# A top-k search on two engines: one halving moved from VectorE's coarse search to ScalarE's fine one

## The chip, the cores and the metric

The kernel runs on one core of a Trainium2 chip. Five engines work from their own instruction queues and meet at semaphores: TensorE (PE in the profile, its weight loads PEld), VectorE (DVE), ScalarE (ACT), GpSimd (POOL) and SyncE (SP), which issues transfers. The metric is the device time of one execution in microseconds. Before the change it is 3453.22 us, the median of three runs (3450.95 to 3453.6).

## The reference

The program is a stack of four gated blocks on x of shape (8, 256, 512): attention-like mixing and a feed-forward part in turn, each added to x. The change lies in the third feed-forward part, which keeps only the largest tenth of its hidden values:

```python
z = x_flat @ ternary_quant(W_syn).T + b_syn        # (rows, 512) @ (512, 2048)
k = max(1, int(N * (1.0 - TARGET_SPARSITY)))       # N = 2048, so k = 204
topv, _ = jax.lax.top_k(z, k)
thresh = topv[:, -1:]
hidden = jnp.where(z >= thresh, jax.nn.relu(z), 0.0)
out = hidden @ ternary_quant(W_out).T + b_out
return layernorm(x + out, gamma, beta)
```

So each of the 2048 rows of x needs the value of its 204th largest hidden element.

## The kernel before

**Tiles.** One of the 8 batches is 256 rows, two tiles (t_ = 0, 1) of 128 rows. A tile's hidden values z5 are 128 partitions x 2048 floats. Three buffers hold z of three batches.

**The search.** The threshold of each row is found by halving an interval. A step counts the elements at or above a middle value and keeps the half that holds the 204th. This is done in two parts, on two engines.

The coarse part works on keys: whole numbers in 16 bits, from 0 to LEVELS, that DVE makes from z (`keys`, line 2204). `COARSE = 14` steps halve the range of the keys. In a step DVE compares both tiles with the middle (`compare`, line 2183, one instruction a tile, written as bf16 zeros and ones), PE adds the 2048 columns of a tile up into 128 by 16 matmuls with an identity (`fold`, line 2074, 32 matmuls a step), and DVE sums these up, tests the count and moves the middle (`narrow`, lines 2188, 2190, 2192). After the last step `hand_over` (lines 2196 to 2201) turns the key found into the lower end of an interval of z, writes its halves, and raises `top5_ready`.

The fine part works on z itself. `FINE = 13` steps: ACT counts by an activation with the sign function and an accumulator (`compare`, line 2149, one instruction a tile and step), and POOL moves the lower end by three small instructions of one column (`narrow`, lines 2014, 2016 and 2018; in the last step 2020 in place of 2018, which raises `low5_found`). ACT's compare of a step waits for POOL's narrowing of the step before on that tile; its first compare of a batch waits for `top5_ready` and for the `low5_found` of the batch before on that tile.

**The periods.** The stage is a pipeline over the batches. In period p (from -1 to 8) DVE searches coarsely in batch p, ACT and POOL finely in batch p - 1, and the rest of the work goes in pieces between the steps k: PE's matmuls of batch p + 1 (`synapse`, line 1955) and DVE's writing of its z (`drain5`, line 1964), its maxima and keys; for batch p - 2 DVE's `select` (line 2209, z kept where it is above the threshold; waits for `low5_found`; in steps 0 and 1), PE's transposes of it (`turn`, line 2085), ACT's copy of their high half (`high`, line 2155, in steps 1 to 8) and DVE's low half (`low`, line 2215), PE's second product (`out`, line 2095), and then DVE's y sum and normalisation; for batch p + 2 the normalised x: PE's transposes (`turn_x`, line 2104, steps 11 and 12), ACT's high half (`x_high`, line 2160, steps 11 and 12) and DVE's low half (`x_low`, line 2238, steps 12 and 13). POOL has a last addition in three parts (`finish`, lines 2039, 2041, 2043), the residual (2025, 2028) and roots (2032, 2033).

**What sets the order.** Each engine's order is written out by hand: every engine has a loop over p and in it a loop over the steps, with the pieces at fixed steps. An engine runs its instructions strictly in that order. Before the change DVE's and PE's loops over the steps count to COARSE and ACT's and POOL's to FINE. The last step (k = 13) of DVE holds the compares, then `x_low` of the second tile, `keys` of the second tile, the y sum of the second tile and the y scale of the first, and then `narrow`; the hand-over comes after the loop:

```python
                    if live(p):
                        narrow(p, k)
                dc.settle()
                if live(p):
                    hand_over(p)
            select(B - 1, 0)
```

`dc.settle()` waits until DVE's counted instructions are written. In period 8 there is no coarse search any more: DVE prepares weights of the next stage in between, and when the fine search of batch 7 is done its selects, transposes and second product follow, alone.

## Time and profile before

| | us |
|---|---|
| median of three runs | 3453.22 |
| the profiled execution, its own time | 3452.0 |
| its span, first to last instruction | 3450.2 |
| DVE busy in the span | 2560.4 (74%) |
| PE busy in the span | 2955.7 (86%) |
| ACT busy in the span | 1631.6 (47%) |
| POOL busy in the span | 935.2 (27%) |

The stage of this change lies between about 1430 and 2090 us of the span. Its periods 3 to 6 take 72.8 us each; period 0 begins at 1439.8, period 1 at 1507.0, period 2 at 1571.6, period 4 at 1713.6, period 5 at 1786.4, period 7 at 1932.2 and period 8 at 1994.8 (DVE's first compare of each, in period 8 its first other work). Busy shares over the span average over stages of quite different make, so the stretches below are read by themselves. A time in a row is the start in us from the span's start, then the duration. Where an engine's instruction starts before the one ahead of it has ended, the two overlap in the engine's pipeline.

### The profile page before, as it was taken

How to read it: one execution, taken by the hardware profiler on the slowest of the kernel's cores; microseconds unless marked ns; L12 is line 12 of the kernel's file. 1: busy time of each engine (PE TensorE's matmuls, PEld its weight loads, DVE VectorE, ACT ScalarE, POOL GpSimd, SP SyncE). 2: the span in 40 equal slices, each digit the busy share in tenths (PEclk: the TensorE clock that was granted, in tenths of full speed). 3: DMA queues.
4: the chain of work that ended last, by engine and by line, in shares of the span. 5: the costliest groups of instructions: out<-in, count | busy, mean ns of one | idle time of the engine just before them, and what ended most of it. 6: DMA issues, size and time to landing. Idle time of an engine off the chain costs nothing.

```text
span 3450.2 us, 50534 instructions
## 1 busy us (share of the span) xinstructions
PE 2955.7 (86%) x18610; PEld 1722.6 (50%) x18610; DVE 2560.4 (74%) x4641; ACT 1631.6 (47%) x2565; POOL 935.2 (27%) x1309
## 2 busy tenths in 40 slices
PE   4999898884688888678788757999999999988998
PEld 2344566663344444456566533454555455544665
DVE  5699669999766667688888877777777777766333
ACT  3000144444345555158778874444454444454443
POOL 2566100000300000035666675222222222211000
PEclk7999999997899999899999978999999999999999
DMA  7233121211211011110000031000000000021000
GB/s 266 86 91 85 41 62 56 62 56 67 57 31 27 23 26 47 59 31 8 1 2 1 1 100 55 1 7 7 1 7 7 1 7 7 1 65 37 13 18 18
DMA packets 52647, 132.55 MB, mean 38 GB/s; under 512 B 6417, under 2 KB 19537, under 8 KB 51153
## 3 DMA queue, kind: packets, MB, share of 16 engines
q1 hardware_dynamic: 43216, 96.11, 9.2%
q10 hardware_dynamic: 9216, 33.56, 3.2%
q8 instruction: 138, 2.26, 0.3%
q14 instruction: 77, 0.62, 0.1%
HBM read 119.03 MB, written 4.19 MB: 36 GB/s over the span
## 4 chain that ended last, share of the span: by engine, by line
PE 50%; DVE 27%; issue 12%; ACT 8%; POOL 3%; DMA 1%; DVEq 0%; SPq 0%; POOLq 0%; ACTq 0%
PE psum L1106 10%; PE psum L517 8%; PE psum L2074 4%; PE psum L2604 3%; PE psum L2563 3%; PE psum L668 3%; DVE area_c L2183 2%; PE psum L2588 2%; PE psum L2573 2%; ACT area_g L2149 2%; PE psum L1955 2%; DVE area_a L1713 2%; PE psum L1361 2%; PE psum L1342 2%; DVE xn L2861 1%
## 5 line engine op out<-in xcount | busy, mean ns | idle before, releaser
L2149 ACT ACTIVATE area_g<-area_a 128x2048 bf16<-128x2048 f32 x156 | 310.7, 1995 | 53.8 <-DVE area_a L2201 33.4
L2074 PE MATMUL psum<-area_c,ident_bf 128*128 128x128 bf16 x3584 | 247.9, 234 | 102.0 <-DVE area_c L2183 102.0
L172 POOL TENSOR_TENSOR rstd<-mean_var,eps_col 128x2 f32<-128x2 f32 x65 | 21.3, 327 | 1047.5 <-DVE mean_var L590 564.4
L2074 PEld LDWEIGHTS psum<-area_c,ident_bf 128*128 128x128 bf16 x3584 | 230.6, 106 | 131.0 <-DVE area_c L2183 124.1
L517 PE MATMUL psum<-area_b,area_g 128*128 128x512 f32 x640 | 278.5, 598 | 4.5 <-DVE x_stream L455 3.0
L2563 PE MATMUL psum<-area_b,stage 128*128 128x512 f32 (+1 forms) x512 | 237.6, 546 | 0.0
L668 PE MATMUL psum<-xT_high,area_a 128*128 128x256 f16 x1024 | 234.8, 278 | 1.4 <-DVE xT_low L605 1.4
L668 PE MATMUL psum<-xT_low,area_a 128*128 128x256 f16 x1024 | 234.4, 278 | 0.0
L2854 DVE TENSOR_REDUCE small<-psum 128x1 f32<-128x384 f32 (+1 forms) x256 | 158.0, 617 | 71.9 <-PE psum L2564 71.1
L2715 ACT ACTIVATE xn<-psum,small 128x384 f32<-128x384 f32 (+1 forms) x256 | 163.5, 639 | 96.0 <-DVE small L2854 95.8
L2480 POOL TENSOR_TENSOR small<-small,half_pow 128x4 f32<-128x4 f32 x96 | 131.7, 1372 | 273.7 <-DVE small L2801 273.7
L517 PEld LDWEIGHTS psum<-area_b,area_g 128*128 128x128 f32 x640 | 122.7, 192 | 159.6 <-issue 154.1
L426 POOL TENSOR_TENSOR area_b<-area_b,area_c 128x512 f32 x128 | 167.5, 1339 | 107.4 <-PE psum L517 106.0
L2588 PE MATMUL psum<-area_g,area_a 128*128 128x512 f16 x672 | 166.2, 380 | 29.4 <-DVE area_g L2867 24.3
L2014 POOL TENSOR_SCALAR area_a<-area_a 128x1 f32<-128x1 f32 x208 | 128.8, 619 | 204.0 <-ACT area_g L2149 195.8
L2724 ACT ACTIVATE area_g<-psum 128x384 f16<-128x384 f32 (+1 forms) x256 | 139.2, 544 | 93.2 <-PE psum L2573 91.4
L1106 PE MATMUL psum<-area_c,xT_high 128*128 128x512 f16 x512 | 178.6, 390 | 0.0
L2472 POOL TENSOR_TENSOR stage<-area_g 128x256 f32<-128x256 f32 x79 | 58.6, 742 | 440.9 <-ACT area_g L2697 311.7
L1713 DVE TENSOR_REDUCE area_a<-psum 128x2 bf16<-128x512 f32 x256 | 163.4, 681 | 16.0 <-PE psum L1320 15.7
L2860 DVE RECIPROCAL small<-small 128x1 f32<-128x1 f32 x256 | 41.6, 163 | 167.9 <-ACT xn L2715 165.0
L2573 PE MATMUL psum<-ident,xn 128*128 128x128 f32 x896 | 145.7, 280 | 19.8 <-DVE xn L2861 19.0
L600 ACT ACTIVATE xT_high<-psum 128x512 f16<-128x512 f32 x18 | 10.5, 581 | 318.3 <-PE psum L581 318.3
(412 smaller groups left out, 7641.8 us busy)
## 6 DMA issues: line engine op xcount, KB each, us to landing
stage<-in_w ACTq DMA_DIRECT2D x24, 512.0 KB, 4.5
stage<-in_w SPq DMA_DIRECT2D x24, 512.0 KB, 3.6
area_g<-in_toeplitz SPq DMA_DIRECT2D x32, 256.0 KB, 2.6
area_b<-in_ctxT SPq DMA_DIRECT2D x15, 512.0 KB, 4.0
area_b<-area_b SPq DMA_DIRECT2D x24, 256.0 KB, 3.7
stage<-in_ctxT SPq DMA_DIRECT2D x9, 512.0 KB, 4.0
x_stream<-in_x SPq DMA_DIRECT2D x4, 1024.0 KB, 8.9
area_c<-in_ctxT SPq DMA_DIRECT2D x4, 1024.0 KB, 15.4
```

What stands on the lines that cost most here:

```text
L426: nc.gpsimd.tensor_tensor(kv[:, par, k, :].rearrange("p (b j i) -> p b j i", b=B, i=HW), vT[:, k, :, cols].unsqueeze(2).broadcast_to([P, B ...
L517: last = nc.tensor.matmul(psum[:, 4 * par + m, :], toep[:, par, (m - k) * P:(m - k + 1) * P], kv[:, par, k, :], start=(k == 0), stop=(k == m))
L668: last = nc.tensor.matmul(out, w[:, k, m * P:(m + 1) * P], xt[:, b % 2, k, :], start=(k == 0 and n == 0), stop=(k == KD - 1 and n == 1))
L1106: r = nc.tensor.matmul(out, u, v, start=(first and n == 0), stop=(last_ and n == 2))
L1713: nc.vector.tensor_reduce(max4[:, st % 2, 4 * u + 2 * n:4 * u + 2 * n + 2], src, AX.X, ALU.max, negate=True).then_inc(sig("max4_ready"), 1)
L2074: last = nc.tensor.matmul(psum[:, 1, t_ * P:(t_ + 1) * P], identb[:, :], above5[:, t_, c * P:(c + 1) * P], start=(c == 0), stop=(c == KE - 1))
L2149: nc.scalar.activation(junk5[t_], z5[b % 3][:, t_, :], ACT.Sign, bias=fine5[:, par, t_:t_ + 1], scale=-1.0, accum_out=signs5[:, t_:t_ + 1] ...
L2563: nc.tensor.matmul(psum[:, 2 + n % 2, 0:nk], qT6[:, u % 2, h, :], kT6[:, b % 2, 0:nk // P, g, :], start=True, stop=False)
L2573: last = nc.tensor.transpose(psum[:, 4 + n % 2, k * P:(k + 1) * P], p6[:, n % 2, k * P:(k + 1) * P], ident[:, :])
L2588: last = nc.tensor.matmul(psum[:, 6, :], v6[:, b % 2, k, vp, g * P:(g + 1) * P], pT6[:, pp, k, :], start=(vp + pp + k == 0), stop=(pp == 1 ...
L2715: nc.scalar.activation(p6[:, n % 2, 0:nk], psum[:, 2 + n % 2, 0:nk], ACT.Exp, bias=nmax6[:, n % 2:n % 2 + 1], scale=-1.0, accum_out=sum6[: ...
L2854: nc.vector.tensor_reduce(nmax6[:, n % 2:n % 2 + 1], psum[:, 2 + n % 2, 0:nk], AX.X, ALU.min).then_inc(sig("nmax6_ready"), 1)
```

## The change

Three numbers change, and one place. The coarse search has 13 steps in place of 14, so the keys run to 2^13 - 1 and the interval that is handed over is twice as wide; the fine search has 14 in place of 13. The loops over the steps of DVE and PE still count to 14 (STEPS5), so that the pieces keep their steps, but the 14th holds no compare, no fold and no narrowing. And the hand-over moves from behind the loop to the narrowing of the 13th step, ahead of the pieces of the 14th.

```diff
-        COARSE, FINE = 14, 13
+        COARSE, FINE, STEPS5 = 13, 14, 14
...
-                for k in range(COARSE):
-                    if live(p):
+                for k in range(STEPS5):
+                    if live(p) and k < COARSE:
                         for t_ in range(TT):
                             fold(p, k, t_)
...
-                for k in range(COARSE):
-                    if live(p):
+                for k in range(STEPS5):
+                    if live(p) and k < COARSE:
                         for t_ in range(TT):
                             compare(p, t_)
...
-                    if live(p):
+                    if live(p) and k < COARSE:
                         narrow(p, k)
+                    if live(p) and k == COARSE - 1:
+                        hand_over(p)
                 dc.settle()
-                if live(p):
-                    hand_over(p)
```

DVE's order at the end of a full period (rows that both have, with - those that go and + those that come; area_a holds the small columns, area_c the compares' result). The first piece is step 12's narrowing and what follows:

```order
 L2188 TENSOR_REDUCE area_a<-psum 128x2
 L2190 TENSOR_SCALAR area_a<-area_a 128x2
-L2192 SCALAR_TENSOR_TENSOR area_a<-area_a 128x2
-L2183 TENSOR_SCALAR area_c<-area_g,area_a 128x2048 x2
+L2196 SCALAR_TENSOR_TENSOR area_a<-area_a 128x2
+L2197 MEMSET area_a 128x2
+L2199 TENSOR_SCALAR area_a<-area_a 128x14 x2
+L2200 TENSOR_TENSOR area_a<-area_a 128x2
+L2201 TENSOR_TENSOR area_a<-area_a 128x2
 L2238 SCALAR_TENSOR_TENSOR xT_low<-psum,xT_high 128x4x128
 L2204 TENSOR_SCALAR area_c<-area_a 128x2048
```

The hand-over takes the place of the 14th step's two compares and stands ahead of the x and key pieces. The second piece is the end of the same period, behind the y sum:

```order
 L2249 BN_AGGR area_a<-area_a 128x2
 L2253 TENSOR_SCALAR area_g<-area_g,area_a 128x512
-L2188 TENSOR_REDUCE area_a<-psum 128x2
-L2190 TENSOR_SCALAR area_a<-area_a 128x2
-L2196 SCALAR_TENSOR_TENSOR area_a<-area_a 128x2
-L2197 MEMSET area_a 128x2
-L2199 TENSOR_SCALAR area_a<-area_a 128x13 x2
-L2200 TENSOR_TENSOR area_a<-area_a 128x2
-L2201 TENSOR_TENSOR area_a<-area_a 128x2
 L2183 TENSOR_SCALAR area_c<-area_c,area_a 128x2048 x2
 L2209 SCALAR_TENSOR_TENSOR area_b<-area_b,area_a 128x2048
```

The next period's compares and its first select now follow the y scale at once. ACT's order at the same place, between one batch's fine search and the next:

```order
 L2149 ACTIVATE area_g,area_a<-area_a 128x2048 x2
 L2160 ACTIVATE xT_high<-psum 128x4x128
+L2149 ACTIVATE area_g,area_a<-area_a 128x2048 x2
 L2149 ACTIVATE area_g,area_a<-area_b,area_a 128x2048 x4
 L2155 ACTIVATE area_c<-psum,scalars 128x512
```

Two compares more stand behind the high half of x and ahead of the next batch's first four. On POOL one more narrowing for each tile stands at the end of each period, ahead of the root of the second tile (lines 2032, 2033) and of the next batch's first narrowing.

## Rows read from the trace of the kernel before

**Rows 1.** Busy time by window: us, each engine's busy us (count), clock, DMA.

```profile
1713.60:1786.40 72.80, 61.19 (x616) 44.85 (x616) 64.58 (x120) 58.17 (x62) 45.89 (x94) 0.92 0.01 1
1932.20:1994.80 62.60, 47.59 (x544) 36.89 (x544) 48.28 (x94) 56.71 (x60) 46.33 (x92) 0.92 0.02 5
```

**Rows 2.** The same view, within period 4: PE, PEld, DVE, ACT, POOL, clock.

```profile
1713.60:1718.90 5.30, 3.59 (x32) 3.33 (x32) 4.45 (x7) 4.96 (x5) 2.56 (x7) 0.50 0.00 0
1732.20:1775.70 43.50, 43.48 (x428) 30.27 (x428) 37.01 (x69) 38.81 (x42) 29.95 (x65) 1.00 0.01 2
```

**Rows 3.** DVE's timeline, start and end of period 4: start, us, instruction, [idle].

```profile
1714.93 2.34 DVE L2209 SCALAR_TENSOR_TENSOR area_b<-area_b,area_a 128x2048 f32<-128x2048 f32 x1
...
1718.92 2.46 DVE L2183 TENSOR_SCALAR area_c<-area_c,area_a 128x2048 bf16<-128x2048 uint16 x2
...
1779.39 0.17 DVE L2190 TENSOR_SCALAR area_a<-area_a 128x2 f32<-128x2 f32 x1
...
1779.79 1.42 DVE L2183 TENSOR_SCALAR area_c<-area_c,area_a 128x2048 bf16<-128x2048 uint16 x2
1781.14 0.68 DVE L2238 SCALAR_TENSOR_TENSOR xT_low<-psum,xT_high 128x512 f16<-128x512 f32 x1
...
1784.53 0.52 DVE L2253 TENSOR_SCALAR area_g<-area_g,area_a 128x512 f32<-128x512 f32 x1
...
1785.41 0.17 DVE L2190 TENSOR_SCALAR area_a<-area_a 128x2 f32<-128x2 f32 x1
...
1786.43 1.41 DVE L2183 TENSOR_SCALAR area_c<-area_g,area_a 128x2048 bf16<-128x2048 uint16 x2
```

**Rows 4.** ACT's timeline, period 4: first and last copy, last compares, next batch.

```profile
1724.53 0.69 ACT L2155 ACTIVATE area_c<-psum,scalars 128x512 f16<-128x512 f32 x1 [2.42 <-PE psum L2085]
...
1760.18 0.67 ACT L2155 ACTIVATE area_c<-psum,scalars 128x512 f16<-128x512 f32 x1
...
1776.22 1.99 ACT L2149 ACTIVATE area_g<-area_a 128x2048 bf16<-128x2048 f32 x1
...
1780.19 0.58 ACT L2160 ACTIVATE xT_high<-psum 128x512 f16<-128x512 f32 x1
1786.55 2.00 ACT L2149 ACTIVATE area_g<-area_a 128x2048 bf16<-128x2048 f32 x1 [5.78 <-DVE area_a L2201]
```

**Rows 5.** POOL's timeline, period 4: the finish at its start, a narrowing at its end.

```profile
1718.89 1.26 POOL L2039 TENSOR_TENSOR area_g<-area_g,area_a 128x512 f32<-128x512 f32 x1
...
1778.40 0.80 POOL L2014 TENSOR_SCALAR area_a<-area_a 128x1 f32<-128x1 f32 x1 [3.07 <-ACT area_g L2149]
```

**Rows 6.** POOL's timeline, period 4: the first narrowing.

```profile
1715.92 1.53 POOL L2014 TENSOR_SCALAR area_a<-area_a 128x1 f32<-128x1 f32 x1 [3.01 <-ACT area_g L2149]
```

**Rows 7.** Timelines at the ends of periods 0 and 1, and period 2's first copy.

```profile
1500.85 0.17 DVE L2190 TENSOR_SCALAR area_a<-area_a 128x2 f32<-128x2 f32 x1
...
1506.97 1.41 DVE L2183 TENSOR_SCALAR area_c<-area_g,area_a 128x2048 bf16<-128x2048 uint16 x2
...
1507.78 2.94 PE L2074 MATMUL psum<-area_c,ident_bf 128*128 128x128 bf16 x32 [2.31 <-DVE area_c L2183]
...
1565.31 0.17 DVE L2190 TENSOR_SCALAR area_a<-area_a 128x2 f32<-128x2 f32 x1
...
1571.63 1.41 DVE L2183 TENSOR_SCALAR area_c<-area_c,area_a 128x2048 bf16<-128x2048 uint16 x2
...
1581.85 0.67 ACT L2155 ACTIVATE area_c<-psum,scalars 128x512 f16<-128x512 f32 x1
```

**Rows 8.** Timelines of ACT, POOL and DVE, end of period 7 to the end.

```profile
1989.92 1.99 ACT L2149 ACTIVATE area_g<-area_a 128x2048 bf16<-128x2048 f32 x1
...
1994.96 2.00 ACT L2149 ACTIVATE area_g<-area_a 128x2048 bf16<-128x2048 f32 x1 [2.96 <-DVE area_a L2201]
...
2062.54 1.99 ACT L2149 ACTIVATE area_g<-area_a 128x2048 bf16<-128x2048 f32 x1
...
1996.45 1.33 POOL L350 TENSOR_TENSOR scalars<-scalars,half_pow 128x6 f32<-128x6 f32 x1 [2.30 <-DVE scalars L315]
...
2063.74 2.35 DVE L2209 SCALAR_TENSOR_TENSOR area_a<-area_a 128x2048 f32<-128x2048 f32 x1 [0.93 <-POOL area_a L2020]
```

## The prediction, made before the changed kernel was run

> **What bounds the kernel now.** I read three views, in this order. First the busy table by period of the top-k stage: in a full period of 72.8 us DVE is busy for 64.6, PE for 61.2, ACT for 58.2, and in the last coarse period (from 1932.2) ACT leads with 56.7 of 62.6 [rows 1]. No engine bounds a period alone, so the second view cuts one period up: from 1732.2 to 1775.7 PE is busy 43.48 of 43.50 us at a granted clock of 1.00 (2.4 GHz), while the first 5.3 us go at 0.50 (1.2 GHz) and there one fold pair takes 3.59 us [rows 2]. So the middle is PE's, and the ends are DVE's: there PE waits for compares. Third, the timelines of DVE, ACT and POOL at a period's end and start. At the end ACT has finished its 26 compares and sits idle for 5.78 us until DVE hands over the next interval [rows 3, 4]. After the last coarse period there is no coarse search beside it any more; ACT's compares go on to 2064.5 and the selects of the last batch follow at once [rows 8]. That stretch is a chain of ACT and POOL, and it ends the stage.
>
> **The change at a full boundary (after periods 2 to 6).** DVE loses its 14th step: two compares, started at 1779.79 and done with at 1781.14 (1.35 us), and one fold sum with its two small instructions (about 0.85), 2.2 us in all; PE loses one fold pair there, in a stretch where it waits anyway. The hand-over, 1.02 us from the last threshold test at 1785.41 to the next compare at 1786.43, now follows the test at 1779.39 and ends at 1780.41 [rows 3]. Next on DVE stands the low half of x, which needs ACT's high half; that starts at 1780.19 and takes 0.58 [rows 4], so DVE starts at 1780.82 instead of 1781.14: 0.4 us of the 2.2 become a new wait. Queued behind it are the keys, the y sum and the y scale, 3.39 us to the last one's start and 0.52 for it [rows 3]. The next period begins at 1781.14 - 0.32 + 3.39 + 0.52 = 1784.73 instead of 1786.43: **1.7 us saved, five times, 8.5 us**. Bounds: 1.4, were the wait 0.7 long, and 2.2 with none.
>
> **The two light boundaries.** After periods 0 and 1 no y work stands in the 14th step, and the narrowing waits for its fold. From the test to the next compare it is 6.12 us (1500.85 to 1506.97) and 6.32 us (1565.31 to 1571.63) [rows 7]. What stays is the hand-over (1.02), the low half and the keys (about 0.6 + 1.3, by their places in the full period's order) and a wait for the keys to be written: 2.95. **Saved 3.2 and 3.4 us.** Against it: the first fold pair of period 1 took 2.94 us because PE had just been working on the removed fold; from a longer idle I give it the 3.59 of the cold stretch [rows 2, 7]: **0.6 us back** (0 to 1.5).
>
> **What ACT and POOL get.** ACT's period ends at 1780.19 + 0.49 with its high half; two compares of 1.98 follow, so the second starts at 1782.67 and ACT is free at 1784.65, 0.1 us before DVE's new period: the 5.78 us idle covers them. POOL takes up a compare 2.18 us after it starts (1776.22 to 1778.40) [rows 4, 5], so POOL's last narrowing would start at 1784.85, just behind DVE's first compare. That matters. A POOL instruction that meets DVE's select takes 1.53 us, to that select's end (1714.93 + 2.34), against 0.80 in another place; and a compare pair that meets POOL's 1.26 us finish takes 2.46 against 1.42 [rows 3, 5, 6]. So POOL's three small instructions wait through compares and select and finish some 4.1 us into the period, and the second compare of ACT's next batch needs them (it started at 2.0). Queued behind on POOL are the y root and the first narrowing of the new batch; these meet the next pair and the next select, which end near 9.2. Then ACT's third compare starts at 9.4 and its first copy of the hidden rows at 13.4 instead of 10.9 (1724.53 - 1713.60).
>
> Who pays for 2.5 us? In a full period nobody: the eight copies run 35.65 us now (to 1760.18) with waits for PE in between; without waits 7 x (2 x 1.99 + 0.57) = 31.9, and the last copy comes at 45.3 instead of 46.6 [rows 4]. The finish moves out of the first compare pair, which gives back about 0.8 (1.04 less a small brush): **0.8 us saved in each of periods 3 to 6, 3.2 us**, with bounds of +1.2 (a later collision gone too, then PE and ACT hold) and -1.0 (one more pair hit). In period 2 there is no finish, and the first copy comes at 10.2 [rows 7]; the new 13 stay, since ACT has few waits to give up: **1.7 us lost** (0 to 2.6). In period 7 ACT is the bound, so **2.5 us lost** (0 to 2.5).
>
> **The end.** In period 7 ACT's last compare starts at 1989.92; two more put it free at 1995.9, and the last batch starts then instead of at 1994.96: **0.9 lost**. POOL's 1.33 us of scale work for the next weights (1996.45), for which DVE waits, and the first narrowings now stand behind one more narrowing and a y root: **0.6 lost** (0 to 2). The last batch has two more compares with nothing beside them: 2 x 1.99 = **4.0 lost**, certain, since the select follows them [rows 8].
>
> Sum: 3.2 + 3.4 + 8.5 + 3.2 - 0.6 - 1.7 - 2.5 - 0.9 - 0.6 - 4.0 = 8.0 us saved. The profiled execution took 3452.0 (span 3450.2); 1.2 below the median 3453.2 and inside the three runs. 3452.0 - 8.0 = **3444 us**. The initial extra memset for the 14th factor and one more column in two small DVE products cost nothing that shows.
>
> The Trainium skill (Perfetto Trace Analysis, Optimizing Scalar/DVE Operations) says that an operation in a DVE performance mode is faster there, but that offloading to Scalar may make sense if DVE is saturated. Read by that alone, DVE's 2.2 us times eight boundaries would give an estimate of 17.6 us saved, 3434. The trace agrees with its first half (0.7 us a compare on DVE, 1.99 on ACT) and has DVE busy at 89%, not at 100, in a full period.
>
> **Rivals.**
> A, *POOL gets in first.* Its last narrowing misses DVE's first compare by 0.1 to 0.2 us only. If it comes ahead, nothing is late for ACT: periods 2 and 7 lose no 1.7 and 2.5. With the finish still moved and 1.2 per period it is 6.6 - 0.6 + 8.5 + 4.8 - 5.5 = 13.8, 3438. For it: the margin. Against: the order 1784.73 before 1784.85 is tied to the same ACT instruction on both sides.
> The Trainium skill (SBUF — State Buffer, SBUF: two separate sides) states that whichever of DVE and GpSimd starts first gets the shared pair for the whole instruction and the other blocks; the trace agrees with the 1.53 and the 2.46 us.
> B, *nothing to measure.* One more DVE block (a select of 2.3 us) in POOL's way each period: the first copy at 15.7, the last at 47.6, 1.0 behind before. Periods 3 to 6 then lose 1.0 each inside instead of saving 0.8, period 2 loses 4.0, period 7 4.8: 6.6 - 0.6 + 8.5 - 4.0 - 4.0 - 4.8 - 5.5 = -3.8, about 3456. For it: POOL's queue is strictly in order. Against: by 9.2 DVE waits for a fold and leaves a gap.
> C, *slower: ACT becomes the bound.* Two such blocks: first copy at 18, last at 50, 3.4 behind before, against 1.7 of the boundary. It decides from a first copy later than about 16.4. Then 6.0 + 8.5 - 13.6 - 6.3 - 7.1 - 5.5 = -18.0, 3470. For it: ACT has to do 4 us more in each period, in a period that is meant to get shorter. Against: ACT has 1.3 us of room and the order on POOL has just one gap to miss.
> D, *the change does not shorten DVE's stretch*, since the pieces of step 14 were waiting for something else: 3452. Nothing in the rows shows such a wait.
>
> **How the numbers follow.** Forecast (3439 to 3449) 0.50; A 0.15; B 0.24; C 0.08; D 0.03. Range 3435 to 3456: it takes in A and most of B and leaves C. A measurement of this kernel tells 0.2% (6.9 us) from no change, so the bounds are 3446.3 and 3460.1. Of the forecast 0.38 lies below the first; with A and 0.02 of B faster has 0.55. Slower has C and 0.01 of B: 0.09. Same 0.36.
>
> **What would show it.** In a full period: the next first compare 69.5 to 71.5 us after the last, the hand-over about 4.3 us ahead of it, a wait of about 0.4 before the low half, POOL's last narrowing at 1.5 to 4 us and ACT's first copy at 13 to 14 us after the period's start, the first compare pair back at 1.4 to 1.6. In period 7 the first copy 2.5 us later. In the last stretch two more compares ahead of the select. I am wrong if the first copy stays at 10.9 (A), comes after 16 (C), or if the boundary saves under 1.4.

## The result, and the profile after

The changed kernel took 3439.76 us (median of 6 runs, 3438.49 to 3440.71) beside 3452.3 of the kernel before (6 runs, 3450.95 to 3455.85). The ratio is 0.996, 95% interval 0.995 to 0.997: 12.5 us faster, where 8.0 were forecast (3444, range 3435 to 3456). A second measurement, beside the experiments, gave 3439.27 and 0.9956 (0.9943 to 0.997). The profiled executions have spans of 3450.2 and 3438.0 us. The stage itself, from DVE's first compare to the first select of the last batch, went from 623.91 to 610.42 us, 13.5 less; the stages around it, which are the same in both kernels, came out 1.3 longer in this pair of profiles.

The stage splits where its rows repeat. A period runs from DVE's first compare to the next period's; inside it I cut at the fourth and the thirteenth fold sum (L2188). All numbers are differences of starts in DVE's timeline, in us:

| | before | after | difference |
|---|---|---|---|
| period 0 | 67.14 | 63.98 | -3.2 |
| period 1 | 64.66 | 60.90 | -3.8 |
| period 2 | 69.14 | 68.19 | -0.9 |
| period 3 | 72.83 | 69.81 | -3.0 |
| period 4 | 72.83 | 71.06 | -1.8 |
| period 5 | 73.29 | 69.60 | -3.7 |
| period 6 | 72.49 | 68.63 | -3.9 |
| period 7, to ACT's start on the last batch | 62.75 | 64.73 | +2.0 |
| from there to the first of the last two selects | 68.78 | 73.52 | +4.7 |
| *of periods 3 to 6: start to fourth sum* | 20.60, 20.60, 21.06, 20.26 | 19.37, 20.62, 19.16, 18.19 | -1.2, 0, -1.9, -2.1 |
| *fourth to thirteenth sum* | 44.74 to 44.75 | 44.74 to 44.75 | 0 |
| *thirteenth sum to the next start* | 7.48 to 7.49 | 5.69 to 5.70 | -1.8 each |

The middle of a full period did not move by 0.01 us; the gain lies in its two ends. Busy time by window answers [rows 1] (window and length, then PE, PEld, DVE, ACT and POOL busy with their counts, PE's granted clock, DMA):

```profile
1705.27:1776.33 71.06, 60.11 (x584) 43.64 (x584) 61.16 (x115) 62.03 (x69) 49.28 (x100) 0.91 0.00 1
1845.92:1914.56 68.64, 59.59 (x584) 43.61 (x584) 60.15 (x113) 61.86 (x68) 48.37 (x100) 0.92 0.01 2
```

In period 4 DVE is 3.4 us less busy than before and ACT 3.9 more; ACT now leads, but neither fills the period. ACT waited 14.6 us in this period before, 5.8 of them for the hand-over; now it waits 8.9, none of them for the hand-over, 4.4 for POOL and 4.5 for PE. Periods 4 and 6 do the same work and differ by 2.4 us.

DVE's timeline at the end of period 4 and the start of period 5 (start and duration in us, then the instruction and in brackets the idle time ahead of it), to be read against [rows 3]:

```profile
1770.64 0.42 DVE L2188 TENSOR_REDUCE area_a<-psum 128x2 f32<-128x256 f32 x1
1771.09 0.17 DVE L2190 TENSOR_SCALAR area_a<-area_a 128x2 f32<-128x2 f32 x1
...
1771.96 0.16 DVE L2201 TENSOR_TENSOR area_a<-area_a 128x2 f32<-128x2 f32 x1
1772.49 0.69 DVE L2238 SCALAR_TENSOR_TENSOR xT_low<-psum,xT_high 128x512 f16<-128x512 f32 x1 [0.37 <-ACT xT_high L2160]
...
1775.90 0.52 DVE L2253 TENSOR_SCALAR area_g<-area_g,area_a 128x512 f32<-128x512 f32 x1
1776.33 1.41 DVE L2183 TENSOR_SCALAR area_c<-area_g,area_a 128x2048 bf16<-128x2048 uint16 x2
1777.66 2.35 DVE L2209 SCALAR_TENSOR_TENSOR area_a<-area_a 128x2048 f32<-128x2048 f32 x1
1780.77 0.42 DVE L2188 TENSOR_REDUCE area_a<-psum 128x2 f32<-128x256 f32 x1 [0.76 <-PE psum L2074]
...
1781.62 1.42 DVE L2183 TENSOR_SCALAR area_c<-area_g,area_a 128x2048 bf16<-128x2048 uint16 x2
```

The hand-over begins its last instruction at 1771.96, 4.4 us ahead of the new period. The low half then waits 0.37 us for ACT's high half. The second compare pair is back at 1.42 us (2.46 in [rows 3]). A compare pair is DVE's two compares of one step, and a fold pair is PE's 32 matmuls on what they wrote.

ACT's timeline at the same place, to be read against [rows 4]:

```profile
1771.88 0.58 ACT L2160 ACTIVATE xT_high<-psum 128x512 f16<-128x512 f32 x1
1772.36 1.99 ACT L2149 ACTIVATE area_g<-area_a 128x2048 bf16<-128x2048 f32 x1
...
1774.34 1.99 ACT L2149 ACTIVATE area_g<-area_a 128x2048 bf16<-128x2048 f32 x1
...
1776.33 1.99 ACT L2149 ACTIVATE area_g<-area_a 128x2048 bf16<-128x2048 f32 x1
...
1780.46 2.00 ACT L2149 ACTIVATE area_g<-area_a 128x2048 bf16<-128x2048 f32 x1 [2.04 <-POOL area_a L2020]
...
1782.47 2.00 ACT L2149 ACTIVATE area_g<-area_a 128x2048 bf16<-128x2048 f32 x1
...
1785.86 2.00 ACT L2149 ACTIVATE area_g<-area_a 128x2048 bf16<-128x2048 f32 x1 [1.29 <-POOL area_a L2018]
...
1787.86 0.67 ACT L2155 ACTIVATE area_c<-psum,scalars 128x512 f16<-128x512 f32 x1
```

The two added compares fill the 5.78 us of idle, and the next batch follows at 1776.33 with no gap. Its second compare waits 2.04 us for POOL, the third starts 6.1 us into the period, the fourth waits 1.29, and the first copy comes at 11.5 us.

POOL's timeline there, to be read against [rows 5, 6]:

```profile
1776.52 1.32 POOL L2014 TENSOR_SCALAR area_a<-area_a 128x1 f32<-128x1 f32 x1 [1.09 <-ACT area_g L2149]
1777.92 2.13 POOL L2016 TENSOR_TENSOR area_a<-area_a 128x1 f32<-128x1 f32 x1
1780.14 0.22 POOL L2020 TENSOR_SCALAR area_a<-area_a 128x1 f32<-128x1 f32 x1
1780.32 0.19 POOL L2032 TENSOR_TENSOR area_a<-area_a,eps_col 128x1 f32<-128x1 f32 x1
1780.59 0.57 POOL L2033 TENSOR_TENSOR area_a<-area_a,half_pow 128x1 f32<-128x1 f32 x1
1781.26 0.32 POOL L2014 TENSOR_SCALAR area_a<-area_a 128x1 f32<-128x1 f32 x1
1781.66 0.19 POOL L2016 TENSOR_TENSOR area_a<-area_a 128x1 f32<-128x1 f32 x1
1781.92 0.51 POOL L2018 TENSOR_TENSOR area_a<-area_a 128x1 f32<-128x1 f32 x1
1782.65 0.56 POOL L2014 TENSOR_SCALAR area_a<-area_a 128x1 f32<-128x1 f32 x1 [0.22 <-ACT area_g L2149]
1783.30 2.07 POOL L2016 TENSOR_TENSOR area_a<-area_a 128x1 f32<-128x1 f32 x1
...
1785.78 1.26 POOL L2039 TENSOR_TENSOR area_g<-area_g,area_a 128x512 f32<-128x512 f32 x1
```

The last narrowing of the old batch is shut out by the compare pair (1.32) and by the select (2.13) and ends at 1780.36, 4.0 us into the period, as forecast. Then DVE waits 0.76 us for a fold and has three short instructions behind it, up to the second compare pair at 1781.62. In that time the y root (L2032, L2033) and the first instruction of the new batch's first narrowing get through; the other two run beside the second pair, in 0.19 and 0.51 us, and are done at 1782.4. The forecast had put all five behind the second pair and the second select. The finish (L2039) starts 9.5 us into the period instead of 5.3.

The Trainium skill (SBUF — State Buffer, SBUF: two separate sides) has the shared pair held for a whole instruction. The rows agree: 0.19 us of POOL work became 2.13, ending with the select that started at 1777.66 and took 2.35.

PE's fold pairs at the start of period 4 and of period 6:

```profile
1706.07 3.44 PE L2074 MATMUL psum<-area_c,ident_bf 128*128 128x128 bf16 x32 [5.37 <-DVE area_c L2183]
1711.23 1.96 PE L2074 MATMUL psum<-area_c,ident_bf 128*128 128x128 bf16 x32 [1.71 <-DVE area_c L2183]
1717.23 3.59 PE L2074 MATMUL psum<-area_c,ident_bf 128*128 128x128 bf16 x32 [3.60 <-DVE area_c L2183]
...
1846.73 3.60 PE L2074 MATMUL psum<-area_c,ident_bf 128*128 128x128 bf16 x32 [5.37 <-DVE area_c L2183]
1852.05 3.59 PE L2074 MATMUL psum<-area_c,ident_bf 128*128 128x128 bf16 x32 [1.72 <-DVE area_c L2183]
1857.71 1.96 PE L2074 MATMUL psum<-area_c,ident_bf 128*128 128x128 bf16 x32 [1.40 <-DVE area_c L2183]
```

One fold pair takes 3.6 us at the granted clock of 0.50, 1.2 GHz (over the third pair of period 4, and in [rows 2]), and 1.96 at 1.00, 2.4 GHz (over the second pair of period 4). In periods 3 to 6 of the change the first pair, after the idle time at the boundary, is always slow (3.4 to 3.6 us); in period 4 the second is fast and the third slow again, in period 6 the second is slow and the third fast. A slow third pair is the dear one: in period 4 the first five of the eight product matmuls behind it are slow too (0.63 us each instead of 0.38), and the fourth sum comes at 20.6 us instead of 18.2. That is the 2.4 us between the two periods. In periods 3 and 5, with third pairs of 3.13 and 3.39 us, the fourth sum comes at 19.4 and 19.2.

The end, to be read against [rows 8]: DVE's wait for the root of the scales, ACT's longest wait after it, and the first of the last two selects:

```profile
1982.51 0.15 DVE L318 TENSOR_SCALAR scalars<-scalars 128x1 f32<-128x1 f32 x1 [4.65 <-POOL scalars L350]
...
1989.30 2.00 ACT L2149 ACTIVATE area_g<-area_a 128x2048 bf16<-128x2048 f32 x1 [3.66 <-POOL area_a L2018]
...
2052.81 2.35 DVE L2209 SCALAR_TENSOR_TENSOR area_a<-area_a 128x2048 f32<-128x2048 f32 x1 [4.89 <-POOL area_a L2020]
```

DVE, which waited 0.93 us for the last narrowing in [rows 8], now waits 4.89: the two compares stand bare at the end.

### The profile page after: what moved, and what is told of

Its sections match the earlier page's. It is cut to its first block, busy times and chain, and to the rows that moved or that the text cites. A ratio compares the mean times of both kernels' runs of the same rounds, so it can differ in the third digit from the quotient of the medians.

```text
span 3438.0 us, 50056 instructions
## 1 busy us (share of the span) xinstructions
PE 2938.0 (85%) x18354; PEld 1708.0 (50%) x18354; DVE 2538.5 (74%) x4602; ACT 1663.7 (48%) x2597; POOL 955.8 (28%) x1357
## 3 DMA queue, kind: packets, MB, share of 16 engines
q8 instruction: 136, 2.23, 0.3%
## 4 chain that ended last, share of the span: by engine, by line
PE 50%; DVE 24%; issue 12%; ACT 10%; POOL 3%; DMA 1%; DVEq 0%; SPq 0%; POOLq 0%; ACTq 0%
PE psum L1106 10%; PE psum L517 8%; ACT area_g L2149 4%; PE psum L2074 4%; PE psum L2604 3%; PE psum L2563 3%; PE psum L668 3%; PE psum L2588 2%; PE psum L2573 2%; PE psum L1955 2%; DVE area_a L1713 2%; PE psum L2095 2%; PE psum L1361 2%; PE psum L1342 2%; DVE xn L2861 1%
## 5 line engine op out<-in xcount | busy, mean ns | idle before, releaser
L2149 ACT ACTIVATE area_g<-area_a 128x2048 bf16<-128x2048 f32 x168 | 334.7, 1997 | 33.3 <-POOL area_a L2018 24.0
L2074 PE MATMUL psum<-area_c,ident_bf 128*128 128x128 bf16 x3328 | 231.1, 234 | 97.6 <-DVE area_c L2183 97.5
L517 PE MATMUL psum<-area_b,area_g 128*128 128x512 f32 x640 | 279.1, 599 | 3.9 <-DVE x_stream L455 2.4
L2074 PEld LDWEIGHTS psum<-area_c,ident_bf 128*128 128x128 bf16 x3328 | 216.2, 106 | 122.9 <-DVE area_c L2183 116.0
L2854 DVE TENSOR_REDUCE small<-psum 128x1 f32<-128x384 f32 (+1 forms) x256 | 158.4, 619 | 70.4 <-PE psum L2564 68.3
```

The costliest lines, as they stand in the source:

```text
L517: last = nc.tensor.matmul(psum[:, 4 * par + m, :], toep[:, par, (m - k) * P:(m - k + 1) * P], kv[:, par, k, :], start=(k == 0), stop=(k == m))
L2074: last = nc.tensor.matmul(psum[:, 1, t_ * P:(t_ + 1) * P], identb[:, :], above5[:, t_, c * P:(c + 1) * P], start=(c == 0), stop=(c == KE - 1))
L2149: nc.scalar.activation(junk5[t_], z5[b % 3][:, t_, :], ACT.Sign, bias=fine5[:, par, t_:t_ + 1], scale=-1.0, accum_out=signs5[:, t_:t_ + 1] ...
L2854: nc.vector.tensor_reduce(nmax6[:, n % 2:n % 2 + 1], psum[:, 2 + n % 2, 0:nk], AX.X, ALU.min).then_inc(sig("nmax6_ready"), 1)
```

## The experiments

The theory at their start: the boundaries gain by the removed step; ACT's added step makes POOL late, which moves the finish out of DVE's second compare pair, and it costs its full time only in period 7 and at the end. Rival H: the early hand-over makes the gain, since it takes ACT's idle away. Rival S: the start of a period is shorter because of the shorter boundary, not of the finish. Rival C: ACT's compares cost their time in every period.

All runs stand beside the kernel before on the same chip (its median lay between 3453.6 and 3454.8 there); the ratio and its interval are to that, and two kernels are compared by their differences from it. The interval of such a difference reaches 3 to 6 us to either side, so variants that lie less than about 5 us apart are told apart by the rows of the stage and not by their times.

**1. The hand-over behind the last pieces again, 13 and 14 halvings.**

```
-                    if live(p) and k == COARSE - 1:
-                        hand_over(p)
                 dc.settle()
+                if live(p):
+                    hand_over(p)
```

> 13 coarse and 14 fine halvings as in the changed kernel, but the hand-over stands behind the period's last pieces again. Theory (the removed step makes the gain, the place of the hand-over gives about 1 us a period by filling a wait): the low half of x still waits for ACT's high half (it started at 1772.49 after a wait of 0.37), now 1.2 us because the hand-over no longer fills that time, and the hand-over's 1.0 us comes behind; each of the five full boundaries is 0.9 to 1.0 longer, the light ones 0.3 to 1.0. ACT idles about 1 us before each new batch, so POOL's last narrowing gets in ahead of DVE's first compare and the second compare of ACT's batch is not 2.04 late; that gives back up to 0.7 in periods 2 and 7. 3443, range 3440 to 3446. Rival H (handing over early is what makes the gain, since ACT's 5.8 us of idle go with it): the boundaries go back to their old length, 9 us of the gain are lost: 3449 or more.

Measured: 3446.85, ratio 0.9979 (0.997 to 0.9989): 7.1 us under before, 5.4 above the change, just above the theory's range. DVE at the end of period 4 and the start of period 5:

```profile
1770.59 0.17 DVE L2190 TENSOR_SCALAR area_a<-area_a 128x2 f32<-128x2 f32 x1
1772.07 0.69 DVE L2238 SCALAR_TENSOR_TENSOR xT_low<-psum,xT_high 128x512 f16<-128x512 f32 x1 [1.31 <-ACT xT_high L2160]
...
1776.64 1.41 DVE L2183 TENSOR_SCALAR area_c<-area_g,area_a 128x2048 bf16<-128x2048 uint16 x2
```

The low half waits 1.31 us instead of 0.37: the hand-over no longer fills that time. From the thirteenth sum to the next start it is 6.50 to 6.52 us at the five full boundaries, against 7.49 before and 5.70 in the change. So of the 1.8 us, 1.0 is the removed step and 0.8 the place of the hand-over. The boundaries did not go back to their old length, as rival H had it, and the theory's 0.9 to 1.0 was a little too high for the place. ACT's first copies came at 9.1 to 10.6 in periods 3 to 6, and the finish came back into DVE's way there: in period 5 it holds up a y scale (1.50 us instead of 0.53), and the second sum is at 10.3, where the change has 9.2 to 9.8. The slow fold pairs lie otherwise too: up to the fourth sum, periods 2, 5 and 6 lose 1.1 to 1.8 us each beside the change, and periods 3 and 4 win 1.0 and 0.4.

**2. 13 and 13 halvings (the change without ACT's added step; the last halving is left out).**

```
-        COARSE, FINE, STEPS5 = 13, 14, 14
+        COARSE, FINE, STEPS5 = 13, 13, 14
```

> 13 coarse and 13 fine halvings: the changed kernel without ACT's added step (the last halving of the interval is left out). Theory: the boundaries keep their gain (3.3, 3.5 and 1.8 each after periods 2 to 6). Without two compares ACT is free 4 us before a new period and POOL's narrowing is out of the way, so ACT's first copy comes at 10.9 us again in periods 4 and 7 and near 10.2 in period 2; that gives back 0.9 in period 2 and some 4.7 in period 7 (last batch starts at 60 us instead of 64.7), 4.7 in the tail. But POOL's finish comes back into the second compare pair (2.4 us instead of 1.42), 1.1 lost in each of periods 3 to 6. 3440 - 0.9 - 4.7 - 4.7 + 4.4 = 3434. Rival S (the front of a period is shorter because TensorE and DVE wait less at the boundary, not because the finish moved): no 4.4 lost, 3430. Rival: ACT's added step costs nothing before the tail: 3435.5 with first copies still at 11.5.

Measured: 3440.59, ratio 0.9959 (0.9945 to 0.9973): 13.4 under before, no better than the change, and 5 short of the theory. DVE's second fold sum and pair in period 5:

```profile
1785.96 0.42 DVE L2188 TENSOR_REDUCE area_a<-psum 128x2 f32<-128x256 f32 x1 [0.76 <-PE psum L2074]
...
1786.85 2.46 DVE L2183 TENSOR_SCALAR area_c<-area_g,area_a 128x2048 bf16<-128x2048 uint16 x2
```

The boundaries keep their 5.7 us without ACT's step, so the two are independent. The finish is back in the second pair (2.46 us, second sum at 10.4 to 10.8), and rival S is out. Up to the second sum, periods 3 to 6 lose 5.1 us together beside the change, for the 4.4 of the theory; in all they lose 8.8, as periods 3 and 6 took 72.76 and 72.66 with all of the third fold pair slow, which the theory had not priced. Period 7 and the end give back 8.1 for 9.4. In period 2 the first copy came at 9.83, early, and yet the thirteenth sum stood at 62.23 against 61.65 before: the first fold sum at 4.44 instead of 3.59 (PE cold) is what period 2 pays here, not a late copy. The last batch started at 59.8 us of period 7, as expected.

**3. 14 and 14 halvings (ACT's added step alone, one halving more than needed).**

```
-        COARSE, FINE = 14, 13
+        COARSE, FINE = 14, 14
```

> 14 coarse and 14 fine halvings: the kernel before with ACT's added step alone (one halving more than wanted). Theory: in the full periods the two compares go into ACT's 5.8 us of idle, the hand-over stays the bound, POOL's last narrowing finds DVE without a collision some 1.8 us ahead of the period's end, and the finish stays in the second compare pair: periods 2 to 6 keep 69.1 and 72.8 us. Period 7: ACT's batch ends 1.0 behind the hand-over, 1.0 lost; tail 4.0 for two compares and 0.6 for POOL's queue. 3452.3 + 5.6 = 3458, range 3455 to 3461. Rival C (ACT's compares cost their time in every period): 3452 + 8 x 4 = 3484. Rival (the added step alone moves the finish and makes part of the gain): periods 3 to 6 shorter by 1.1 each, 3453.5.

Measured: 3458.45, ratio 1.0012 (1.0002 to 1.0022): 4.5 slower, inside the theory's range. The boundaries are 7.48 us, and the second pair of period 5 still takes 2.46. From the start of period 7 to the first of the last selects it is 136.64 us against 131.53 before: 5.1 of the expected 5.6. The added compares are hidden in a full period and bare at the end; rival C is out.

**4. The change, but 14 and 13 halvings for the last batch.** The constants become lists by batch, and each counter a sum over them:

```
-        COARSE, FINE, STEPS5 = 13, 14, 14
+        C5, F5, STEPS5, FINE = [13] * 7 + [14], [14] * 7 + [13], 14, 14
-                pe.wait_ge(sig("above5_ready"), (b * COARSE + k) * TT + t_ + 1)
+                pe.wait_ge(sig("above5_ready"), (sum(C5[:b]) + k) * TT + t_ + 1)
...
```

> The changed kernel with 14 coarse and 13 fine halvings for the last batch alone, 13 and 14 for the other seven. Theory: in period 7 ACT is the bound (its last batch starts 64.7 us after the period's start, DVE's hand-over is done at 59.5), so one more coarse step of 3.7 us hides there, and two compares of 1.99 leave the unshadowed tail: 3440 - 4.0 = 3436, range 3434 to 3438. Rival (the tail is held by DVE's splitting of the next weights or by POOL's queue, not by ACT's compares): 3439 to 3441. Rival (the longer coarse search delays the hand-over or the root of the scales): 3441 to 3444.

Measured: 3437.19, ratio 0.9953 (0.9936 to 0.9969): 16.8 under before, 4.2 below the change by the medians, which the intervals do not tell apart; the rows do. From the start of period 7 to the first of the last selects it is 134.57 us against 138.25: 3.7 of the expected 4.0. The full periods 3 to 6, though their instructions are those of the change, took 68.63, 68.64, 68.62 and 69.82; experiment 12 takes that up.

**5. Handing over early without a step less: 14 and 13 halvings, test and hand-over of step 14 ahead of that step's pieces.**

```
+                    if live(p) and k == COARSE - 1:
+                        narrow(p, k)
+                        hand_over(p)
                     if 1 <= bx <= B and k in (12, 13):
                         x_low(bx, k - 12)
...
-                    if live(p):
+                    if live(p) and k < COARSE - 1:
                         narrow(p, k)
                 dc.settle()
-                if live(p):
-                    hand_over(p)
```

> 14 coarse and 13 fine halvings as before, but the 14th test and the hand-over stand ahead of that step's pieces (low half of x, keys, y sum, y scale): handing over early, without a step less. Theory (early hand-over pays only by the 0.8 us in which the low half of x waits anyway, and the removed step by 1.0): here the pieces no longer cover the 14th fold, so DVE waits for it about 1.4 us at each of the five full boundaries, and at the two light ones the pieces' 1.9 us come behind the fold: 5 x 1.4 + 2 x 1.9 = 11 us slower than before, less what ACT's start 2 to 3 us ahead of DVE's new period gives: 3454 + 8 to 11, some 3463. Rival H (the early hand-over itself is worth several us, as it takes ACT's idle of 5.8 us away): 3448 or less. No change: 3454.

Measured: 3473.82, ratio 1.0047 (1.003 to 1.0064), 16 us slower by the ratio. Ahead of the fourteenth sum DVE waits 1.39 us for its fold, and from the thirteenth sum to the next start the five full boundaries are 1.4 us longer, the light ones 1.9 and 1.2; the theory had 1.4 and 1.9. The rest was not expected: the periods from 0 to 6 are 1.2 to 2.7 longer each, and from the start of period 7 to the last selects it is 137.23 us against 131.53, where the fourth sum comes at 23.1 us instead of 18.5 behind slow fold pairs. The pieces were the cover of that fold. Rival H falls: early alone costs.

**6. 12 and 15 halvings.**

```
-        COARSE, FINE, STEPS5 = 13, 14, 14
+        COARSE, FINE, STEPS5 = 12, 15, 14
```

> 12 coarse and 15 fine halvings: one more step moved from DVE to ACT, handed over behind step 12. Theory: ACT becomes the bound of every period with a batch of its own: 30 compares of 1.98, eight copies of 0.57, two high halves of 0.48 and some 4 us of waits for POOL at the start make 69, against 68.6 to 71 of the changed kernel, and 62 in period 1 against 60.9; period 0, without ACT, is 3.3 shorter. Last batch starts 4.0 later, tail 4.0 longer. Against the changed kernel: -3.3 + 1 - 2 + 8 = 4 slower, 3445 beside a before of 3454, range 3441 to 3449. Rival D (DVE stays the bound, each boundary shortens by another 1.8 to 3.3): 3433. Rival (ACT's lateness adds up from period to period): above 3452.

Measured: 3461.52, ratio 1.0019 (1.0009 to 1.0029): slower than before, 19 above the change. The theory had the bound right and the size wrong (69 a period; 71.3 came, 72.4 in period 2, and the last selects 20 us later than in the change). ACT in period 5, at its start and near its end, and then DVE at its start:

```profile
1787.68 2.00 ACT L2149 ACTIVATE area_g<-area_a 128x2048 bf16<-128x2048 f32 x1 [0.16 <-POOL area_a L2020]
1792.35 2.00 ACT L2149 ACTIVATE area_g<-area_a 128x2048 bf16<-128x2048 f32 x1 [2.57 <-POOL area_a L2018]
...
1843.78 0.60 ACT L2160 ACTIVATE xT_high<-psum 128x512 f16<-128x512 f32 x1 [2.29 <-PE psum L2104]
```

```profile
1784.47 2.35 DVE L2209 SCALAR_TENSOR_TENSOR area_a<-area_a 128x2048 f32<-128x2048 f32 x1 [1.69 <-POOL area_a L2020]
```

ACT ends its old batch 2 us inside the new period, so DVE's first select now waits for POOL (1.69 us), the first copy comes at 15.0 and everything behind follows it. This is the prediction's rival C, reached by one step more.

**7. The change with matmuls that nobody reads, where PE waits.** 20 at the end of periods 2 to 6, 12 behind each of the first two fold pairs:

```
+            def warm(n):
+                for _ in range(n):
+                    nc.tensor.matmul(psum[:, 3, :], w5_syn[:, 0, 0:P], w5_syn[:, 0, 0:512], start=True, stop=True)
...
+                    if 2 <= p < B and k < 2:
+                        warm(12 if k == 0 else 12)
+                if 2 <= p < B - 1:
+                    warm(20)
```

> The changed kernel with matmuls that nobody reads, put on TensorE where it waits: 20 of 512 columns at the end of periods 2 to 6, 12 each behind the first and the second fold pair of periods 2 to 7 (into a bank of PSUM that is free then). Theory (the first three fold pairs of a period partly run at half the clock because TensorE has just been idle, and which of them does makes the periods 68.6, 69.8 or 71.1 long): fold pairs of 1.96 instead of up to 3.6, fourth fold sum at 17 to 18.2 us in every period instead of 18.2 to 20.6; 1 to 2 us a full period, 3441 - 7 = 3434, range 3430 to 3438. Rival P (POOL and ACT, not TensorE, set the pace there: first copy at 11.5 in any case): 3440 to 3442 with folds of 1.96. Rival J (the added matmuls make real fold pairs late): 3444 or more.

Measured: 3440.32, ratio 0.996 (0.9946 to 0.9974): 14.5 under before, the same as the change. PE's first fold pair of period 5, POOL's first narrowing and ACT's third compare and first copy there:

```profile
1775.72 1.96 PE L2074 MATMUL psum<-area_c,ident_bf 128*128 128x128 bf16 x32 [1.06 <-DVE area_c L2191]
```

```profile
1780.25 2.89 POOL L2014 TENSOR_SCALAR area_a<-area_a 128x1 f32<-128x1 f32 x1
```

```profile
1783.85 2.00 ACT L2157 ACTIVATE area_g<-area_a 128x2048 bf16<-128x2048 f32 x1 [2.71 <-POOL area_a L2018]
...
1787.84 0.67 ACT L2163 ACTIVATE area_c<-psum,scalars 128x512 f16<-128x512 f32 x1
```

In periods 3 to 6 the first three fold pairs run at the full clock (1.96 us each) and the first two sums come early (3.59, 8.49), but DVE now leaves POOL no gap for the first narrowing, which takes 2.89 us to the second select's end (0.32 in the change): ACT's third compare waits 2.71 us, the first copy comes at 12.9 instead of 11.5, DVE's next low half waits 1.25 us for it, and periods 3 to 6 are 69.3 to 70.4. Rival P holds: with PE quick, POOL and ACT set the pace.

**8. The kernel before with POOL's finish one step later in its queue.**

```
-                    if live(p - 3) and k < 6:
-                        finish(p - 3, k // 3, k % 3)
+                    if live(p - 3) and 1 <= k < 7:
+                        finish(p - 3, (k - 1) // 3, (k - 1) % 3)
```

> 14 coarse and 13 fine halvings as before, but POOL's six finish pieces stand one step later in its queue. Theory (in the changed kernel the finish left the second compare pair because POOL's queue is later there, and that is worth 1.1 us in each of periods 3 to 6): second fold sum at 9.4 us instead of 10.5, with nothing else changed; 4.4 us, 3454 - 4.4 = 3449.5, range 3447 to 3452. Rival (the collision only moves to the next pair, and the front's gain in the changed kernel is the clock's): 3454, second sum at 9.4 but fourth at 20.6 as before. Rival (the later finish hits more): 3456 or more.

Measured: 3446.92, ratio 0.9975 (0.9966 to 0.9985): 7.9 faster, where 4.4 were expected. In period 4 the second and third pairs:

```profile
1720.19 1.42 DVE L2183 TENSOR_SCALAR area_c<-area_c,area_a 128x2048 bf16<-128x2048 uint16 x2
...
1725.09 1.42 DVE L2183 TENSOR_SCALAR area_c<-area_c,area_a 128x2048 bf16<-128x2048 uint16 x2
```

Both pairs are free (2.46 and 2.44 before), and periods 3 to 6 take 71.32, 70.48, 71.94 and 69.86. Up to the second sum the four periods gain 4.5 us, the theory's 4.4; another 3.3 come between the second and the fourth sum, where the third pair is free in most of them and the slow fold pairs lie otherwise too. So the place of the finish, with what follows from it, is worth 1.4 to 2.6 us a period, with no step moved between DVE and ACT.

**9. The change once more.**

> The changed kernel itself once more, on the same chip as the two below. Theory and every rival: 12 to 14 us under before. What its profile tells apart is whether the full periods differ among themselves as they did in the first profile (69.8, 71.1, 69.6 and 68.6 us). Theory (which of the first three fold pairs meets the slow clock changes from period to period and from run to run): again between 68.6 and 71.1, in another order. Rival (each period has its own fixed cost): the same order.

Measured: 3439.27, ratio 0.9956 (0.9943 to 0.997). Periods 3 to 6 took 69.83, 71.05, 69.59 and 68.64, the lengths of the first profile in the same order. The theory of this run fell: in these two runs the lengths did not change.

**10. Experiment 4 with the finish one step later** (the edits of 4 and 8 together).

> 14 and 13 halvings for the last batch, 13 and 14 for the others, and POOL's six finish pieces one step later in its queue. Theory: ACT's first narrowings of a batch no longer stand behind a finish piece of 1.26 us, so the 1.29 and 0.27 us waits ahead of ACT's fourth and fifth compare shrink; the second compare pair is free of the finish as it is already; 0.3 to 0.8 in each of periods 3 to 7, 2 to 4 us less than without the shift: 3454 - 16.8 - 3 = 3434. Rival Q (the shift was worth its 8 us in the kernel before because the finish left the second pair, and here it has left it already): no change, 17 under before. Rival (the finish now meets later pairs of a stretch that PE bounds): 1 to 3 slower, 14 to 16 under before.

Measured: 3428.38, ratio 0.9927 (0.9913 to 0.994): 25.8 under before, 9 below experiment 4 by the medians (4.3 between the two profiled executions), more than expected. Periods 3 to 6 take 68.23, 68.23, 68.23 and 68.11, with copies every 4.54 us from 11.53 on; from the start of period 7 to the selects it is 132.4 against 134.6. It is the fastest kernel here, 11 to 13 us under the two measurements of the change, and rival Q falls. Not all of the stage's 6.4 us are the finish's: 1.4 of them lie in period 1, where no finish runs.

**11. Experiment 4 with POOL's root of the scales earlier.**

```
-                if p == B:
-                    prep_pool(pool, 6, 6)
...
                             narrow(p - 1, k, t_)
+                            if p == B - 1 and k == FINE - 1 and t_ == 0:
+                                prep_pool(pool, 6, 6)
```

> 14 and 13 halvings for the last batch, 13 and 14 for the others, and POOL's 1.33 us root for the next weights' scales (DVE waits 2.9 to 4.65 us for it) ahead of the last narrowing of the batch before the last instead of behind it and a y root. Theory: the two selects of 4.6 us start 1.5 us earlier, and the narrowing of the last batch that they block comes free that much earlier; of this 1 to 1.5 us reach the end: 3454 - 16.8 - 1.2 = 3436, and nothing else moves. Rival (the selects then block an earlier narrowing, or the last batch waits elsewhere in POOL's queue): no change or 1 slower.

Measured: 3435.75, ratio 0.9949 (0.9936 to 0.9963), not to be told from experiment 4. From period 7's start to the selects it is 135.85 against 134.57, so the rival is right: the selects start earlier, but they now block the y root (2.49 us) and the next narrowing (2.23), which had been through before.

**12. The change, its search started later** (the second key rounding of the first batch done three times over).

```
                     if p == -1 and k < 2:
-                        keys(0, k)
+                        for n in range(1 + 2 * k):
+                            dc.settle()
+                            keys(0, k)
```

> The changed kernel with the second key rounding of the first batch done three times over, so that the coarse search starts some 2.6 us later and nothing else of it is changed. Theory T (which of a period's first fold pairs meets the slow clock depends on when the stage starts, since kernels with the same instructions up to period 6 had period 1 at 60.9 or 62.3 and periods 3 to 5 at 69.6 to 71.1 or at 68.6 all three): the fold pairs of 3.6 and of 1.96 us stand in another order in period 0, and periods 1 and 3 to 6 come out unlike 60.9, 69.8, 71.1, 69.6 and 68.6, by 1 us or more in one at least. The time: 2.6 for the delay, less or more than that by up to 4: 3440 to 3447. Rival U (the order belongs to the program alone): the same lengths as in both profiles of the changed kernel to 0.1 us, and 2.6 slower, 3443.

Measured: 3442.03, ratio 0.9971 (0.996 to 0.9983). Busy time by window, periods 2 to 5 of this kernel:

```profile
1570.21:1639.98 69.77, 61.55 (x584) 45.37 (x584) 59.43 (x114) 63.29 (x69) 40.28 (x95) 0.89 0.01 1
1639.98:1710.93 70.95, 59.98 (x584) 43.53 (x584) 61.18 (x115) 62.03 (x69) 49.41 (x100) 0.91 0.01 1
1710.93:1780.50 69.57, 58.95 (x584) 43.18 (x584) 60.69 (x115) 61.95 (x69) 48.88 (x100) 0.94 0.00 1
1780.50:1849.14 68.64, 59.58 (x584) 43.59 (x584) 60.26 (x116) 61.86 (x69) 48.84 (x100) 0.92 0.01 1
```

The lengths 69.8, 71.0, 69.6 and 68.6 are those of periods 3 to 6 of the change, one period earlier, and period 6 took 68.63 again. Rival U falls: the same instructions came in another order of lengths. The order goes with the start of the stage in the profile: at 1442.4 and 1442.6 (both runs of the change) period 1 took 60.9 us and periods 3 to 6 took 69.8, 71.1, 69.6 and 68.6; at 1438.9 and 1438.5 (experiments 4 and 11) period 1 took 62.3 and periods 3 to 6 took 68.6 three times and then 69.8; here, at 1444.6, the change's sequence comes one period earlier. That the start is the cause is argued from these five profiles; these kernels differ in their programs too.

## Why the prediction was right, and where not

The sign and the place of the gains were right. Of the size, 4.5 us were missing, one step of the mechanism was wrong (POOL's and ACT's start of a period), and the cold fold was charged in one period where it cost nothing and not in the next, where it did. The stage by itself gave 5.5 us more than forecast; that the stages around it came out 1.3 longer, which brought the time nearer to the forecast, was luck. By its own steps:

- **The full boundary, 1.7 us five times.** Measured 1.85 after period 2 and 1.8 after the others, 9.0 for 8.5, with the forecast wait (0.37 for 0.4). Experiment 1 splits it: 1.0 for the step, 0.8 for the place of the hand-over. Experiment 5 shows that the place is worth something only where it fills a wait.
- **The light boundaries, 3.2 and 3.4.** From the thirteenth sum to the next start they lost 3.3 and 3.45. Right.
- **Cold first fold, 0.6 in period 1.** The pair did take 3.59, and the first sum came 0.66 later. But the second pair, 3.34 before, ran in 1.96, so the period up to its thirteenth sum won 0.3 instead. The same cold pair came in period 2, where the prediction did not charge it.
- **Period 2, 1.7 lost by a late first copy.** 0.9 were lost, and most of it not by that: experiment 2 loses 0.6 with an early copy, behind a cold first pair (sum at 4.44 for 3.59). The cause of the other 0.3 is not shown. Right sign, wrong cause.
- **What ACT and POOL get.** Right up to POOL's last narrowing (done 4.0 us into the period, 4.1 forecast) and ACT's second compare (4.1). The step that failed is the next: "these meet the next pair and the next select, which end near 9.2". DVE waits 0.76 us for a fold just then, and POOL gets five small instructions through by 1782.4. The time between the select's end at 1717.27 and the next pair at 1718.92 in [rows 3] could have told it. ACT's third compare started at 6.1 for 9.4, the first copy at 11.5 for 13.4, which is 0.6 us late where 2.5 were forecast. Between those two times DVE waited for a fold in the kernel before as well, as the next row shows, and five small POOL instructions ran there (1717.54 to 1718.94).

```profile
1718.04 0.42 DVE L2188 TENSOR_REDUCE area_a<-psum 128x2 f32<-128x256 f32 x1 [0.77 <-PE psum L2074]
```

- **Period 7 and its end, 2.5 + 0.9 lost.** 2.0, from that same step: the last copy is 1.06 late instead of 2.5, then two compares of 1.99, less the 2.96 us of idle.
- **POOL's queue and the tail, 0.6 + 4.0.** 4.7. Right.
- **The finish, 0.8 us in each of periods 3 to 6.** From the first to the second fold sum it gave 1.0, 1.1, 1.4 and 0.7, 4.3 in all for 3.2; another 0.9 net came before the first and between the second and the fourth sum, with the slow third pairs now here, now there (1.3 worse in period 4, 1.6 better in period 6). How much of this net 0.9 belongs to the edit is open: the same instructions in another order of slow pairs took 277.8 (experiment 12) and 275.7 us (experiment 4) for periods 3 to 6, against 279.1 in the change. Experiment 8 shows that the finish's place is a gain by itself, experiment 2 that the change owes it to ACT's added step. Beside experiment 2, the compares cost 8.1 us in period 7 and at the end; by making POOL late they win 5.1 of it back up to the second sums of periods 3 to 6. Another 3.7 come back behind the second sums, where the finish and the slow fold pairs are not told apart.

Measured terms: -3.2 - 3.8 - 9.0 + 0.9 - 5.2 + 2.0 + 4.7 = -13.6 from rounded parts, -13.5 by the two timelines.

Of the rivals, A (POOL first) gave nearly the right time, 3438, for the wrong reason: its condition failed, since the narrowing does wait through compares and select. B and C did not come, but C is real: experiment 6 reaches it. D is out by the boundary rows. The estimate of 17.6 us, from DVE's 2.2 us at eight boundaries, was too high: a full boundary gave 1.8, and ACT's added compares cost 6.7 in period 7 and at the end. That the clock moves a full period by up to 2.4 us stands in no term of the prediction, which priced the slow clock for the first pair of period 1 alone; it lies within the width of the range. What stays open is why the third pair meets the slow clock at just those starts; the traces show when, and no run here varies it finely.

## What to carry to other kernels

When two engines share a search, ask at the hand-over which wait it can fill, and charge the moved work where nothing stands beside it: here at the end and in the last period, 6.7 us, of which the split of the last batch alone (experiment 4) gives 3.7 back. A small engine that writes one number a step (POOL) is worth reading instruction by instruction: moving six of its instructions by one step in its queue gave 7.9 us in the kernel before, where the whole change gave 12.5. And before a gap of some tenths of a percent is put down to an edit, see whether repeating stretches with the same instructions have the same length in both kernels.

## What the runs showed of the hardware that was not expected

The granted clock's fall and rise kept an order of their own: the same program repeated the lengths of its full periods to 0.02 us (69.81, 71.06, 69.60, 68.63 and 69.83, 71.05, 69.59, 68.64), while with a start later by 2.2 us in the profile the whole sequence came one period earlier. The Trainium skill (TensorE: Matmul & The Clock Gate, Part 1: The HAM clock gate) says that the number of slow matmuls of one kernel varies from run to run with the phase at the kernel's start. The two profiles of the change do not show this: one program came out alike both times. Experiment 12 moves the stage within the program, not that phase. The first three fold pairs at the full clock gave nothing that could be measured (experiment 7, 14.5 us under before beside 12.5 and 14.9 for the change): a wait for a slow fold was also the gap in which POOL worked.
